# Scatter order of two token pieces, places of the last piece, numbering of results and the first tile list in a transformer layer with routed experts

### Which function is being tuned?

```
x = x + attention(layernorm(x))             # 16 heads of 8, rotary positions
xf = layernorm(x)                           # 4096 tokens
gates = sigmoid(xf @ Wg)                    # 8 experts
vals, idx = top_k(gates, 2); vals = vals / vals.sum(-1)
shared = (silu(xf @ Ws1) * (xf @ Ws3)) @ Ws2
routed = for both choices of each token: vals * ((silu(xf @ We1[e]) * (xf @ We3[e])) @ We2[e])
out = x + (shared + routed) / 3
```

### What was edited?

Four things. GpSimd scatters the first choices of piece 2 ahead of the second choices of piece 1; each kind of mark gets a semaphore of its own. VectorE works out the places of the last piece ahead of shared chunk 2 instead of behind chunk 4. Results are numbered so that a partition's eight results of a chunk lie side by side in `ys`. The first tile list, until now made in four parts in iteration 14, is made in one go in iteration 16.

```diff
-        ys_v = ys[0:2 * T, :].rearrange("(t p k) d -> p t k d", p=P, k=2)
+        ys_v = ys[0:2 * T, :].rearrange("(c p n) d -> c p (n d)", p=P, n=2 * CT)
...
-                sp.dma_start(Y[h][:, at:at + CT, :, :], ys_v[:, c * CT:(c + 1) * CT, :, :]).then_inc(y_ld[c], 16)
+                sp.dma_start(Y[h][:, at:at + CT, :, :].rearrange("p t k d -> p (t k d)"), ys_v[c, :, :]).then_inc(y_ld[c], 16)
...
-            for g in range(1, NG):
-                first_marks(g)
-                scatter(g, 0, 0, GT[g])
-                second_marks(g)
-                scatter(g, 1, 0, GT[g])
+            first_marks(1)
+            scatter(1, 0, 0, GT[1])
+            first_marks(2)
+            scatter(2, 0, 0, GT[2])
+            second_marks(1)
+            scatter(1, 1, 0, GT[1])
+            second_marks(2)
+            scatter(2, 1, 0, GT[2])
...
                 if i == NB - 1:
+                    dve.wait_ge(lo_ok, NB)
+                    dve.wait_ge(hi_ok, NB)
                     route_top(1)
...
-                if i == NB - 2:
-                    dve.wait_ge(lo_ok, NB)
-                    dve.wait_ge(hi_ok, NB)
+                reduce(8); reduce(9)
+                reduce(10); reduce(11)
+                if i == NB:
                     tiles_ready(0)
-                reduce(8); reduce(9)
-                if i == NB - 2:
                     tiles_from(0)
-                reduce(10); reduce(11)
+                    tile_experts(0)
+                    tile_rows(0)
                 if tail:
                     normalise()
...
-                if i == NB - 2:
-                    tile_experts(0)
...
-                if i == NB - 2:
-                    tile_rows(0)
...
             route_places(2)
+            route_slots(2)
+            route_next(2)
             for c in range(2, SH1):
                 shared(c)
                 residual(c - 1)
-            route_slots(2)
-            route_next(2)
...
-        c[p, C_ID:C_ID + NT] = 2 * (P * np.arange(NT) + p)
+        c[p, C_ID:C_ID + NT] = 2 * (CT * (P * (np.arange(NT) // CT) + p) + np.arange(NT) % CT)
```

More of the change, by code:

```diff
@@ L204, in layer_kernel @@
         zeros_ok = sem("zeros_ok")
-        zero_st = sem("zero_st"); mark_ok = sem("mark_ok"); back_ok = sem("back_ok")
+        zero_st = sem("zero_st"); mark_ok = [sem(f"mark_ok{k}") for k in range(2)]; back_ok = sem("back_ok")
         rt = sem("rt")
@@ L403, in first_marks @@
                 rows = slice(GT0[g], GT0[g] + GT[g])
-                pool.tensor_scalar(XN2[:, rows, D + 1], GW[:, rows, 0], 1.0, None, ALU.mult).then_inc(mark_ok, 1)
-                pool.wait_ge(mark_ok, 2 * g + 1)
+                pool.tensor_scalar(XN2[:, rows, D + 1], GW[:, rows, 0], 1.0, None, ALU.mult).then_inc(mark_ok[0], 1)
+                pool.wait_ge(mark_ok[0], g + 1)
             def second_marks(g):
@@ L411, in second_marks @@
                 pool.tensor_scalar(XN2_ID[:, lo:hi, D], cst[:, C_ID + lo:C_ID + hi], 1.0, None, ALU.add)
-                pool.tensor_scalar(XN2[:, lo:hi, D + 1], GW[:, lo:hi, 1], 1.0, None, ALU.mult).then_inc(mark_ok, 1)
-                pool.wait_ge(mark_ok, 2 * g + 2)
+                pool.tensor_scalar(XN2[:, lo:hi, D + 1], GW[:, lo:hi, 1], 1.0, None, ALU.mult).then_inc(mark_ok[1], 1)
+                pool.wait_ge(mark_ok[1], g + 1)
             def rows_back(i):
```

### Where does the old version spend its time?

The page is one execution under the profiler, slowest core; times in us unless marked ns, Lnnn a source line. Parts: engine busy times, 40 slices in busy tenths (PEclk is TensorE's granted clock), DMA queues, the critical chain, the costliest instruction groups (busy, mean ns, idle before and its releaser), DMA issues. The chain is left out here.

```text
span 512.5 us, 11838 instructions
## 1 busy us (share of the span) xinstructions
PE 457.9 (89%) x3529; PEld 356.3 (70%) x3529; DVE 372.7 (73%) x907; ACT 295.4 (58%) x696; POOL 361.5 (71%) x586
## 2 busy tenths in 40 slices
PE   4589999999999999999999999589893999999980
PEld 3246777777777777767777666346793999999750
DVE  5478688788888878999989997356563655666347
ACT  2115668768777876776676668432361566666410
POOL 4695977687688768767765777876767777777700
PEclk9759999999999999999999999879997999999995
DMA  5342163424223422422320211114312333333187
GB/s 160 90 116 50 40 134 92 78 66 102 54 63 87 94 49 61 102 54 60 91 62 19 60 49 46 47 48 99 101 58 68 102 99 91 90 95 90 53 255 241
DMA packets 50829, 43.76 MB, mean 85 GB/s; under 512 B 7776, under 2 KB 46688, under 8 KB 50768
## 3 DMA queue, kind: packets, MB, share of 16 engines
q1 hardware_dynamic: 46448, 34.09, 27.7%
q0 software_dynamic: 4320, 8.92, 5.1%
HBM read 15.56 MB, written 13.27 MB: 56 GB/s over the span
## 5 line engine op out<-in xcount | busy, mean ns | idle before, releaser
L895 DVE TENSOR_REDUCE MX<-ps 128x2 f32<-128x512 f32 x256 | 169.0, 686 | 38.4 <-PE ps L1208 36.2
L549 ACT ACTIVATE PR<-ps 128x512 f32<-128x512 f32 x256 | 147.7, 601 | 64.8 <-PE ps L1226 63.0
L1208 PE MATMUL ps<-KZ,QK 96*128 96x512 f32 x256 | 119.7, 474 | 12.0 <-DVE MX L895 6.1
L1226 PE MATMUL ps<-QK,KZ 128*128 128x256 f32 x512 | 113.5, 306 | 0.2 <-ACT PR L549 0.2
L1226 PEld LDWEIGHTS ps<-QK,KZ 128*128 128x128 f32 x512 | 90.4, 190 | 29.4 <-issue 18.5
L455 POOL TENSOR_SCALAR KZ<-QK,cst 128x256 fp32r<-128x256 f32 x192 | 88.8, 479 | 0.0
L1468 PE MATMUL ps<-tok,VX 128*128 128x128 f32 x568 | 76.4, 279 | 2.1 <-DVE VX L1107 2.1
L395 POOL DMA_INDIRECT xs<-XN,SLOT x64 | 63.7, 996 | 19.1 <-issue 17.0
L1177 PE MATMUL ps<-PR,VX 128*32 128x256 f32 x1024 | 74.0, 385 | 0.9 <-ACT PR L549 0.9
L1468 PEld LDWEIGHTS ps<-tok,VX 128*128 128x128 f32 x568 | 70.3, 195 | 2.8 <-DVE VX L1107 2.8
L1208 PEld LDWEIGHTS ps<-KZ,QK 96*128 96x128 f32 x256 | 50.3, 198 | 30.7 <-DVE MX L895 17.7
(11 more groups left out here) (152 smaller groups left out, 670.6 us busy)
## 6 DMA issues: line engine op xcount, KB each, us to landing
QK<-HL SPq DMA_DIRECT2D x192, 64.0 KB, 2.1
KZ<-xs SPq DMA_DIRECT2D x71, 65.0 KB, 2.0
KZ<-ys SPq DMA_DIRECT2D x8, 512.0 KB, 7.4
up_raw<-in_w_up SPq DMA_DIRECT2D x9, 256.0 KB, 2.9
out<-X SPq DMA_DIRECT2D x8, 256.0 KB, 2.3
QK<-QK SPq DMA_DIRECT2D x16, 96.0 KB
xs<-ZT SPq DMA_DIRECT2D x3, 455.0 KB, 5.3
dn_raw<-in_w_down SPq DMA_DIRECT2D x9, 128.0 KB, 2.7
```

The source lines that it names most:

```text
L549: act.activation(PR[:, h % 8, :, :], ps[:, SB + (pb + h) % 3, :].rearrange("p (a t) -> p a t", a=TT), ACT.Exp, scale=SCALE).then_inc(ex_ok, 1)
L895: dve.tensor_reduce(MX[:, qt, 2 * hp:2 * hp + 2], ps[:, SA + u % 2, :].rearrange("p (h k) -> p h k", h=2), op=ALU.max, axis=AX.X).then_inc ...
L1208: mm(ps[:, SA + u % 2, :], QK[0:KA, pa, 0, g, qt * P:(qt + 1) * P], KZ[0:KA, pa, g, j:j + 2, :], start=True, stop=True).then_inc(sa_ok, 1)
L1226: last = mm(ps[:, SB + (pb + h) % 3, kt * S:(kt + 1) * S], KZ[:, pb, g, j, kt * P:(kt + 1) * P], QK[:, pb, 0, g, :], start=True, stop=True)
```

### What were the times without the change?

| | |
|---|---|
| time, median of three runs | 513.96 us (513.36 to 515.3) |
| the profiled execution, its own time | 514.35 us |
| its span in the profile | 512.5 us |
| TensorE matmul busy | 457.9 us (89%) |
| VectorE busy | 372.7 us (73%) |
| GpSimd busy | 361.5 us (71%) |
| scatters of tokens (L395), 64 | 63.7 us busy |
| stores of results (L424), 45 and 26 | 48.8 and 27.0 us busy |
| loads of results (L351), 8 of 512 KB | 7.4 us each to landing |

### What happened to the run time?

Change in run time: -0.73%.

| | before | after |
|---|---|---|
| median of 8 runs each | 513.74 us | 509.75 us (508.16 to 511.2) |
| ratio, 95% interval | | 0.9927 (0.9901 to 0.9952) |
| the profiled execution, its own time | 514.35 us | 510.36 us |
| its span | 512.5 us | 508.6 us |

The account below looks back on a forecast made before the run. GpSimd's queue was taken as the bound: its first result store, behind 64 scatters, holds up tile 16. The sum was 513.96 - 4.23 (waits) - 0.5 (clock) = 509.2 us, range 507.4 to 511.6.

Parts of the forecast that it names:

- The two waits are covered by the scatters put between: GpSimd's scatters: with the new order several scatters cover each landing, so the waits of 1.43 and 2.80 us should go.
- Together they are worth 4.23 us: GpSimd's scatters: losing its waits of 1.43 and 2.80 us for its own first choices saves 4.23 us.
- The places of the last piece must be there in time: Condition on VectorE's places: ready at an estimated 352.4 us, asked for by GpSimd at about 355.5, some 3 us in hand.
- The forecast's way to slower: Last places still come only near 365 us: GpSimd waits some 9.5 us, time about 519 us; chance of slower 0.03.
- The whole of it reaches the end, since TensorE still runs out of tiles: TensorE at tile 16: restart near 390.8 us, after it runs out of tiles at 387.05, so all 4.23 us count.
- The shorter idle gives back 0.5 us of clock: TensorE's two tiles after the restart: a shorter idle may give back up to 1.8 us; 0.5 was counted.
- The first list's move and the new result numbers give nothing: VectorE's 5.96 us idle is about the list's length, so little gain; longer result fetches give nothing, final sums await the shared part.

### Why was the prediction right?

The main cause of the measured gain is that GpSimd no longer waits for its own first scatters to land, so that its first result store goes out earlier and TensorE gets its seventeenth tile (tile 16, counted from 0) earlier: the tiles share 16 buffers, and tile 16 can be loaded only when the first result has been stored. In the profiles the store moved from 390.13 to 384.73 us, TensorE's wait for that tile from 8.00 to 3.14 us, and its restart from 395.05 to 390.39. With the new order of scatters and the early places alone the kernel took 510.24 us against 513.15. The forecast was 509.2 us with this mechanism; 509.75 was measured, 4.0 us less than before.

That the sum came out so close is partly luck. In the two profiles compared TensorE's wait fell by 4.86 us, more than the 4.23 of the forecast, and the slower tiles behind it took back about 1 us, where the forecast had 0.5 us given back.

The points of the forecast, one by one:

- *The two waits are covered by the scatters put between.* Right: none of the five profiles with the new order has either wait. With the new order and the early places alone the ratio was 0.9941 (0.9916 to 0.9966); with the rest of the change alone the kernel took 513.10 us against 513.15, ratio 0.9999.
- *Together they are worth 4.23 us.* This was the term least well sized. It came from one execution, in which one landing took long. In two other executions with the old order the waits were 1.59 and 1.39, and 1.43 and 1.41 us, about 2.9 in all. Over three profiles on either side (the kernel before, its list and numbers changed, and the change with the old order; the change twice, and the new order and early places alone) the two waits were 3.35 us in the mean. The first store moved by more, 4.2 us (means 388.84 and 384.59), since GpSimd had also ended the ten first choices of the middle piece 0.7 us earlier in the latter three (354.18 against 354.92). Single executions lie at 353.27 to 355.09 there, so that may be their spread. The restart moved by 3.5 us (393.73 and 390.25), because in those three the store's landing and the load behind it took 0.6 to 0.9 us longer.
- *The places of the last piece must be there in time.* Right, and it is what the change depends on: they were written at 352.03 us and asked for at 354.29. (The forecast put the asking at about 355.5, where the first wait of before begins; by its row that wait began at 355.09, 356.52 less 1.43.) With them left behind the shared chunks, GpSimd waited 10.86 us and the kernel took 521.32 us, 1.65% more than before. The forecast's way to slower had 519.
- *The whole of it reaches the end, since TensorE still runs out of tiles.* Right in the main: it waits 3.14 us still. The restart came 4.66 us earlier and the end of the span 3.9 us; the difference went mostly into slower tiles, the next point. When the places came late, the first store came 11.4 us later than with the whole change, and the end 10.6 us later. With six result stores moved further ahead that wait went too, and 507.64 us were measured, against 510.01 for the change in the same series.
- *The shorter idle gives back 0.5 us of clock.* Wrong in the profile that was compared with: the tiles after the restart took 2.83 and 2.78 us, not 2.83 and 1.83, so the clock cost about 1 us more than before. It is no fixed gain or loss. One execution of the changed kernel waited 3.14 us and had a granted clock of 0.50 behind it; another waited 3.30 us and had 1.00, and its tile stage was 1.8 us shorter (108.42 against 110.24). In all four profiles with a longer wait, 5.39 to 13.99 us, the clock fell, and so it did behind the 3.72 us with the new order and early places alone. The tile stage (from the first tile's up projection to the shared chunk behind the tiles) without TensorE's waits in it is 104.7 and 105.0 us in the two profiles where the clock did not fall and 105.6 to 106.8 in the six where it did, so an estimate is that a fall costs 0.6 to 2.2 us here. By the means of the three profiles on either side, this rest of the stage became 0.3 us shorter.
- *The first list's move and the new result numbers give nothing.* Right in sum, ratio 0.9999 (0.9973 to 1.0024). VectorE's idle time of 5.96 us in iteration 16 shrank to 0.34. The earlier end of attention became a longer wait of TensorE for GpSimd's last scale, 4.1 instead of 2.9 us, and the tiles began at 367.32 instead of 367.26. The SyncE queue issued the eight loads of results in 3.86 instead of 7.03 us, but the final sums began right behind the last shared chunk in either case.

On the clock the Trainium skill, page "TensorE: Matmul & The Clock Gate", "Part 1: The HAM clock gate", says of the rise behind the first matmuls that the gate's watching runs freely and does not start anew with a kernel, so that the moment of the change varies. The two profiles of the changed kernel, 0.50 after 3.14 us and 1.00 after 3.30, show that a fall varies too; that it has the same reason no run shows.

On the waits the page "Perfetto Trace Analysis" of the Trainium skill, section "DMA Instruction — SWDGE (GPSIMD)", says that the end the profile shows is the end of writing descriptors (the single orders that make up a transfer), not of moving data. The trace agrees: the last scatter ahead of the second wait is shown to end at 378.67 us, and its landing let GpSimd go on only at 381.47.

What stays open: the changed kernel with the old order of scatters took 514.39 us against 513.15, ratio 1.003 (1.0004 to 1.0057), though its first store was earlier than that of the kernel before. The clock may be a part of it: its granted mean was under 0.95 in seven of the ten executions, against four of 25 of the kernel before and one of 28 with the new order and the early places. But with the list and the numbers changed alone it was under 0.95 in nine of ten, without the early places, and the time was no longer than before (513.10 against 513.15). So the early places are not what lowers that clock, and a low clock alone need not cost time; no run tells what the 1.2 us are. The step from the old order to the new within the whole change, 514.39 to 509.75 us, is more than GpSimd's two waits there (1.43 and 1.41 us) and holds something else besides, which may be the clock.

### What carries over to other kernels?

Where an engine must wait for its own transfer before it may overwrite the source, put the next independent transfers between the two; the wait goes without taking away any work, but only if the inputs of those transfers are ready in time, so move their producer first and check both times. A ring hands a late first store on to whoever fills it, so look at the first release of a buffer, not at the rate. Take a wait's price from several profiles, and give a clock that may or may not fall a range instead of a number.

### What did the hardware show unexpectedly?

Whether TensorE's clock fell behind a wait of 3.1 to 3.3 us differed between two executions of one kernel, and the shorter wait was the one with the fall. Times of one kernel spread: 510.77 to 516.23 us in 25 runs of the kernel before. The four of them with a mean granted clock under 0.95 had spans of 510.1 to 513.8 us, the others 509.0 to 512.5, so the clock may be a part of that and is not all of it.

The way from the first result store to the load that waits for it was longer when the store was issued around 385 us. It took 2.95 us before and 3.72 after, by the starts of GpSimd's L424 and of the SyncE queue's L331. In the kernel before, that load was:

```profile
393.08 12.29 SPq L331 DMA_DIRECT2D KZ<-xs  x10
```

The two other profiles with a store at 384 to 385 us have 3.62 and 3.97 us, and the five with a first store at 378 or from 387 on have 2.95 to 3.03; two of these five have the new order too, so the order itself is not the reason. What the store meets at that time was not tried.
